# Attention stage of a four-layer kernel: two units' scores issued ahead of q, k and v of the second half, with maxima, reciprocals and the first half's sum reordered

### Which function is being tuned?

```python
def _mhsa(x, a_ng, a_nb, qkv_w, qkv_b, rel_w, out_w, out_b):
    B, T, D = x.shape                      # 4, 256, 64; H = 4 heads, hd = 16
    h = _ln(x, a_ng, a_nb)
    qkv = (h @ qkv_w.T + qkv_b).reshape(B, T, 3, H, hd)
    ...
    scores = jnp.einsum('bhqd,bhkd->bhqk', q, k) * hd ** (-0.5)
    ...
    attn = jax.nn.softmax(scores + bias[None], axis=-1)
    o = jnp.einsum('bhqk,bhkd->bhqd', attn, v).transpose(0, 2, 1, 3).reshape(B, T, D)
    return o @ out_w.T + out_b

x = x + _mhsa(_ln(x, g_mhsa, b_mhsa), ...)
x = x + _conv(_ln(x, g_conv, b_conv), ...)
```

### What was edited?

- TensorE issues the scores of units 0 and 1 between the transposes of half 1 and its q, k and v. Unit 1 no longer waits for half 1.
- PA and PB are then taken by scores, so q and k of half 1 go to PC, and v of half 1 to PD.
- VectorE takes the maxima of units 0 and 1 ahead of q, k and v of half 1, and the reciprocals of unit 0 between q and k.
- In later rounds the order is maxima of u, reciprocals of u-1, copy of u-2; it was maxima of u, copy of u-2, reciprocals of u.
- The ten unread matmuls ahead of unit 2's scores are gone; the others stay.
- For the last unit, GpSimd multiplies two of the four blocks and ScalarE the other two.
- The first half's output projection comes ahead of the transposes of unit 6; the first half's sum, and its moments, lie between the last units' operations. The second half's sum comes after the first half's second moments instead of ahead of its affine step.

```diff
@@ -410,7 +410,9 @@
 
                     for u in range(2 * B):
                         pool.wait_ge(sem("c_r"), u + 1)
-                        pool.tensor_tensor(c_p[:, u % 3], c_p[:, u % 3], c_r[:, u].unsqueeze(2).to_broadcast([P, 4, HW]), ALU.mult)\
+                        n = 4 if u < 2 * B - 1 else 2
+                        pool.tensor_tensor(c_p[:, u % 3, 0:n], c_p[:, u % 3, 0:n],
+                                           c_r[:, u, 0:n].unsqueeze(2).to_broadcast([P, n, HW]), ALU.mult)\
                             .then_inc(sem("c_p"), 1)
 
         @block.scalar
@@ -690,6 +692,11 @@
                                    bias=c_nmax[:, u, k:k + 1], accum_out=c_sum[:, u, k:k + 1]).then_inc(sem("c_exp"), 1)
                 if u >= 4 and u % 2 == 0:
                     attended(u // 2 - 2)
+            act.wait_ge(sem("c_r"), 2 * B)
+            for k in range(2, 4):
+                last = act.activation(c_p[:, (2 * B - 1) % 3, k], c_p[:, (2 * B - 1) % 3, k], ACT.Identity,
+                                      scale=c_r[:, 2 * B - 1, k:k + 1])
+            last.then_inc(sem("c_p_high"), 1)
             attended(B - 2)
             attended(B - 1)
 
@@ -1105,10 +1112,10 @@
                     step(dve.scalar_tensor_tensor(ln_aff[:, t], ln_mid[:, t], ln_r[:, r, t:t + 1], cst(b), ALU.mult, ALU.add))
                 settle()
 
-            def pair(src, g, b, late, r=0):
-
-
-                moments(src, 0, 0)
+            def pair(src, g, b, late, r=0, begun=False):
+
+                if not begun:
+                    moments(src, 0, 0)
                 centre(src, 0, g)
                 late[0]()
                 affine(0, r, b)
@@ -1156,23 +1163,6 @@
             feed_forward_sum(0, c_x[:, 0], 0)
 
             pair(c_x[:, 0], "c_mhsa_g", "c_mhsa_b", second_half(c_x[:, 0], lambda: feed_forward_sum(0, c_x[:, 0], 1)))
-            dve.wait_ge(sem("c_q_place"), 1)
-            dve.wait_ge(sem("c_k_place"), 1)
-            for h in range(2):
-                for i in range(2):
-                    dst, src, scale, place = ((c_q, PB, 1.0, c_q_place), (c_k, PC, cst("k_scale"), c_k_place))[i]
-                    dve.wait_ge(sem("c_qk_psum"), 2 * h + i + 1)
-                    dve.scalar_tensor_tensor(dst[:, columns(h)].rearrange("p (b l) -> p b l", l=HW),
-                                             src[:, columns(h)].rearrange("p (b l) -> p b l", l=HW),
-                                             scale, place[:].unsqueeze(1).to_broadcast([P, 2, HW]), ALU.mult, ALU.add)\
-                       .then_inc(sem("c_qk"), 1)
-                for i in range(2):
-                    dve.wait_ge(sem("c_v_psum"), 2 * h + i + 1)
-                    src, col = ((PD, h * 512), (PC, (1 - h) * 512))[i]
-                    last = dve.tensor_tensor(c_v[:, HALF * h + i:HALF * h + HALF:2], src[:, col:col + 2 * P].rearrange("p (t c) -> p t c", t=2),
-                                             cst("c_v_b").unsqueeze(1).to_broadcast([P, 2, P]), ALU.add)
-                last.then_inc(sem("c_v"), 1)
-
             def greatest(u):
                 dve.wait_ge(sem("c_scores"), u + 1)
                 dve.tensor_reduce(c_nmax[:, u], (PA, PB)[u % 2][:, :].rearrange("p (k j) -> p k j", k=4), AX.X, ALU.max,
@@ -1188,13 +1178,33 @@
                 dve.wait_ge(sem("c_exp"), 4 * u + 4)
                 dve.reciprocal(c_r[:, u], c_sum[:, u]).then_inc(sem("c_r"), 1)
 
-            for u in range(2 * B + 2):
-                if u < 2 * B:
-                    greatest(u)
-                if u >= 2:
-                    turned_probs(u - 2)
-                if u < 2 * B:
-                    parts_of_sum(u)
+            dve.wait_ge(sem("c_q_place"), 1)
+            dve.wait_ge(sem("c_k_place"), 1)
+            for h in range(2):
+                if h == 1:
+                    greatest(0)
+                    greatest(1)
+                for i in range(2):
+                    dst, scale, place = ((c_q, 1.0, c_q_place), (c_k, cst("k_scale"), c_k_place))[i]
+                    src = PC[:, i * 512:i * 512 + 512] if h else (PB, PC)[i][:, 0:512]
+                    if h == 1 and i == 1:
+                        parts_of_sum(0)
+                    dve.wait_ge(sem("c_qk_psum"), 2 * h + i + 1)
+                    dve.scalar_tensor_tensor(dst[:, columns(h)].rearrange("p (b l) -> p b l", l=HW),
+                                             src.rearrange("p (b l) -> p b l", l=HW),
+                                             scale, place[:].unsqueeze(1).to_broadcast([P, 2, HW]), ALU.mult, ALU.add)\
+                       .then_inc(sem("c_qk"), 1)
+                for i in range(2):
+                    dve.wait_ge(sem("c_v_psum"), 2 * h + i + 1)
+                    src, col = (PC if i == 1 and h == 0 else PD), (512 if i == 1 and h == 0 else i * 512)
+                    last = dve.tensor_tensor(c_v[:, HALF * h + i:HALF * h + HALF:2], src[:, col:col + 2 * P].rearrange("p (t c) -> p t c", t=2),
+                                             cst("c_v_b").unsqueeze(1).to_broadcast([P, 2, P]), ALU.add)
+                last.then_inc(sem("c_v"), 1)
+
+            for u in range(2, 2 * B):
+                greatest(u)
+                parts_of_sum(u - 1)
+                turned_probs(u - 2)
 
             def attention_sum(h):
                 dve.wait_ge(sem("c_att_psum"), h + 1)
@@ -1203,8 +1213,13 @@
                 residual_sum(dve.tensor_tensor(c_x[:, 1, half(h)], src, c_base[:, half(h)], ALU.add))
 
             attention_sum(0)
-
-            pair(c_x[:, 1], "c_conv_g", "c_conv_b", second_half(c_x[:, 1], lambda: attention_sum(1)))
+            parts_of_sum(2 * B - 1)
+            turned_probs(2 * B - 2)
+            moments(c_x[:, 1], 0, 0)
+            turned_probs(2 * B - 1)
+
+            pair(c_x[:, 1], "c_conv_g", "c_conv_b", (lambda: None, lambda: (attention_sum(1), moments(c_x[:, 1], 0, 1)),
+                                                     lambda: None), begun=True)
             dve.wait_ge(sem("cleared"), 4)
             margin = KC // 2
             for h in range(2):
@@ -1701,27 +1716,6 @@
             pe.wait_ge(sem("c_q_place"), 1)
             feed_forward(0, "f1")
 
-            keep_busy(PA[:, 512:1024], 14)
-            for h in range(2):
-                turn_normed(h, P)
-                keep_busy(PA[:, (1 - h) * 512:(1 - h) * 512 + 512], 3)
-                turned_out()
-                if h == 1:
-                    pe.wait_ge(sem("c_v"), 1)
-                for i, (dst, w) in enumerate(((PB, "c_w_q"), (PC, "c_w_k"))):
-                    rows = slice(C * i, C * i + C)
-                    pe.matmul(dst[:, columns(h)], cst(w, C * i, C * i + C), c_in[rows, columns(h)], start=True, stop=True)\
-                      .then_inc(sem("c_qk_psum"), 1)
-                if h == 1:
-                    pe.wait_ge(sem("c_qk"), 2)
-                for t in tiles(h):
-                    i = t % 2
-                    dst, col = ((PD, h * 512), (PC, (1 - h) * 512))[i]
-                    col += t % HALF // 2 * P
-                    last = pe.matmul(dst[:, col:col + P], c_in[C * i:C * i + C, t * P:(t + 1) * P], cst("c_w_v", C * i, C * i + C),
-                                     start=True, stop=True)
-                    if t % HALF >= 2:
-                        last.then_inc(sem("c_v_psum"), 1)
 
             def scores(u):
 
@@ -1729,8 +1723,6 @@
                 pe.wait_ge(sem("c_qk"), 2 if b < 2 else 4)
                 if u >= 2:
                     pe.wait_ge(sem("c_exp"), 4 * (u - 1))
-                elif u == 1:
-                    pe.wait_ge(sem("c_qk"), 4)
                 for k in (0, 2, 1, 3):
                     r = slice(32 * (2 * hp + k // 2), 32 * (2 * hp + k // 2) + 32)
                     last = pe.matmul((PA, PB)[u % 2][:, k * HW:(k + 1) * HW],
@@ -1738,12 +1730,37 @@
                                      start=True, stop=True)
                 last.then_inc(sem("c_scores"), 1)
 
+            keep_busy(PA[:, 512:1024], 14)
+            for h in range(2):
+                turn_normed(h, P)
+                keep_busy(PA[:, (1 - h) * 512:(1 - h) * 512 + 512], 3)
+                turned_out()
+                if h == 1:
+                    scores(0)
+                    scores(1)
+                    pe.wait_ge(sem("c_v"), 1)
+                for i, w in enumerate(("c_w_q", "c_w_k")):
+                    rows, dst = slice(C * i, C * i + C), (PC[:, i * 512:i * 512 + 512] if h else (PB, PC)[i][:, 0:512])
+                    pe.matmul(dst, cst(w, C * i, C * i + C), c_in[rows, columns(h)], start=True, stop=True)\
+                      .then_inc(sem("c_qk_psum"), 1)
+                for t in tiles(h):
+                    i = t % 2
+                    dst, col = (PC if i == 1 and h == 0 else PD), (512 if i == 1 and h == 0 else i * 512)
+                    col += t % HALF // 2 * P
```

(32 more changed lines are left out.)

### What does the profiler show before the change?

The page is one execution under the profiler, slowest core; times in us unless marked ns, Lnnn a source line. Parts: engine busy times, 40 slices in busy tenths (PEclk is TensorE's granted clock), DMA queues, the critical chain, the costliest instruction groups (busy, mean ns, idle before and its releaser), DMA issues.

```text
span 449.0 us, 5477 instructions
## 1 busy us (share of the span) xinstructions
PE 372.7 (83%) x1877; PEld 198.2 (44%) x1877; DVE 315.4 (70%) x683; ACT 185.4 (41%) x306; POOL 184.2 (41%) x130
## 2 busy tenths in 40 slices
PE   2889994895787767877879999987898798878994
PEld 1468873541232223333355444454565383534441
DVE  3485623569999989899975249867566899476275
ACT  3466444468765557566611001351653403611101
POOL 4575961005899999689853000130553000100000
PEclk9989996697799999999995999998799999979998
DMA  8700000000000000000000000000000000000001
GB/s 335 305 1 1 2 2 1 0 0 0 2 0 0 0 0 0 0 0 1 0 1 0 0 1 1 0 1 0 0 2 1 0 1 1 1 0 1 0 1 23
DMA packets 1464, 7.76 MB, mean 17 GB/s; under 512 B 288, under 2 KB 672, under 8 KB 928
## 3 DMA queue, kind: packets, MB, share of 16 engines
q1 hardware_dynamic: 1440, 7.45, 4.2%
HBM read 7.19 MB, written 0.26 MB: 17 GB/s over the span
## 4 chain that ended last, share of the span: by engine, by line
PE 27%; DVE 22%; ACT 4%; POOL 3%; issue 3%; DVEq 0%; POOLq 0%
PE psum_b L1514 4%; PE psum_a L1653 3%; PE psum_b L1653 3%; DVE ln_stats L873 3%; DVE room L1224 3%; POOL room L341 2%; PE psum_a L1591 2%; DVE ln_aff L1105 2%; DVE ln_mv L876 2%; ACT room L689 2%; DVE ln_mid L1098 2%; PE psum_c L1602 2%; DVE room L1080 2%; PE psum_d L1669 2%; PE psum_c L1669 2%
## 5 line engine op out<-in xcount | busy, mean ns | idle before, releaser
L341 POOL TENSOR_TENSOR room<-room 128x1024 f32<-128x1024 f32 x31 | 72.9, 2357 | 10.8 <-PE psum_b L1514 6.9
L1514 PE MATMUL psum_b<-room,pack_g 128*128 128x512 f32 x120 | 57.0, 599 | 7.3 <-POOL room L341 7.3
L1514 PEld LDWEIGHTS psum_b<-room,pack_g 128*128 128x128 f32 x120 | 22.0, 190 | 29.9 <-issue 18.1
L570 ACT ACTIVATE room<-room,m_a 128x1020 f32<-128x1020 f32 x28 | 31.9, 1139 | 6.5 <-DVE room L982 4.4
L272 POOL TENSOR_TENSOR room<-room 128x768 f32<-128x768 f32 x8 | 21.5, 2712 | 13.9 <-ACT room L458 5.6
L788 DVE TENSOR_TENSOR room<-room 128x1536 f32<-128x1536 f32 x8 | 22.4, 2852 | 3.2 <-PE psum_b L1321 3.2
L1602 PE MATMUL psum_c<-pack_low 128*128 128x512 bf16 x86 | 23.7, 426 | 0.0
L584 ACT ACTIVATE room<-psum_c 128x1024 f32<-128x1024 f32 x18 | 18.4, 1023 | 12.1 <-PE psum_c L1493 10.9
L426 ACT ACTIVATE ln_ve<-ln_mv,pack_gx 128x4 f32<-128x4 f32 x20 | 5.9, 297 | 41.2 <-DVE ln_mv L876 41.2
L413 POOL TENSOR_TENSOR room<-room,c_r 128x1024 f32<-128x1024 f32 x8 | 15.2, 1894 | 18.9 <-DVE c_r L1189 18.9
L578 ACT ACTIVATE room<-psum_c 128x1024 f32<-128x1024 f32 x14 | 14.3, 1024 | 19.6 <-PE psum_c L1487 19.6
(11 more groups left out here) (373 smaller groups left out, 872.7 us busy)
## 6 DMA issues: line engine op xcount, KB each, us to landing
pack_gc<-in_gc SPq DMA_DIRECT2D x1, 1593.0 KB, 13.7
pack_gm<-in_gm SPq DMA_DIRECT2D x1, 1196.0 KB, 10.4
pack_gm<-in_gm SPq DMA_DIRECT2D x1, 1192.0 KB, 16.1
pack_g<-in_g SPq DMA_DIRECT2D x1, 1151.5 KB, 6.4
pack_g<-in_g SPq DMA_DIRECT2D x1, 1012.0 KB, 8.1
pack_gx<-in_gx SPq DMA_DIRECT2D x1, 640.5 KB, 3.5
out<-room SPq DMA_DIRECT2D x2, 128.0 KB, 2.4
pack_low<-in_low SPq DMA_DIRECT2D x1, 224.0 KB, 8.1
```

Of the source, the lines that this page charges most:

```text
L341: pool.tensor_tensor(m_hc[:, k % 2], m_h[:, k % 2], m_cs[k], ALU.mult).then_inc(sem("m_hc"), 1)
L570: act.activation(m_da[:, d, k % 2].rearrange("p (b l) -> p b l", l=HW)[:, :, lo:hi], m_dt[:, d].rearrange("p (b l) -> p b l", l=HW)[:, :, ...
L1514: last = pe.matmul(PB[:, h * 512:(h + 1) * 512], ident, m_hc[:, slot, h * 512:(h + 1) * 512], start=first, stop=last_one, skip_group_check ...
```

### What were the times without the change?

| what | value |
|---|---|
| median of 3 runs | 449.6 us (446.74 to 454.42) |
| the profiled execution | 450.94 us, span 449.0 us, mean granted TensorE clock 0.927 |
| TensorE, VectorE, ScalarE, GpSimd busy in the span | 372.7, 315.4, 185.4, 184.2 us |
| first q, k of half 1 on TensorE | starts at 309.19 us |
| first maxima of a unit | start at 313.23 us |
| last copy of transposed probabilities | 343.57 to 344.79 us |
| sum of the second half behind attention | starts at 347.53 us |
| one maxima, one reciprocal, one copy of a unit on VectorE | 1.2, 0.18, 1.22 us |

### What was expected?

With the exponentials out of VectorE's loop, TensorE at 3.1 us a unit was to be the bound. The terms 1 + 2 + 0.5 + 0.5, about 4 us, took 449.6 to 445.6 us, range 440.5 to 450.5.

### What happened to the run time?

Run time went down by 0.71%.

The changed kernel takes 446.08 us in the median (444.05 to 451.75, 20 executions) against 449.98 us before (446.74 to 454.42, 20 executions). The ratio is 0.9929, with a 95% interval of 0.9903 to 0.9954: 0.7% or 3.2 us faster. Ratios are taken without the executions that ran over 1.5% longer than the fastest of their kernel, so they are not the quotients of the medians beside them. The profiled execution took 446.17 us, its span is 444.3 us (449.0 before), and its mean granted clock 0.929 (0.927).

What follows compares the result with a forecast made beforehand.

Steps and rivals of the forecast that it cites:

- the early start: Start of attention: unit 0's scores at about 308.4 us, not 312; first maxima some 3 us earlier, about 2 us gained.
- a new order of VectorE's steps in each round: Later rounds: exponentials leave VectorE's loop, TensorE becomes the bound; about 0.2 us a unit, about 1 us in all.
- a halved last multiplication: Last unit: halving GpSimd's 1.9 us saves about 0.9, the projection moved ahead gives some back; 0.5 us in the sum.
- the order of the sums at the end: End: affine step (0.88 us) and moments leave the path; inverse roots still wait for ScalarE's last copy; about 0.5 us.
- the stretch at the lower level: TensorE at 318 to 324 us, granted clock 0.58: may move without the ten unread matmuls, but hardly vanish.
- The way to a slower kernel: Fillers gone, scores placed at low clock: TensorE stays there two more units, each 2.4 us dearer, ending at 451 us.

### Why was the prediction right, and where its sum was not?

The prediction was 445.6 us, 4 us below the time before, in a range of 440.5 to 450.5. Measured were 446.08 against 449.98 us, ratio 0.9929. The total was right, in part by luck: two of its four terms were wrong in opposite directions. The four were 2 us for the early start, 1 for a new order of VectorE's steps in each round, 0.5 for a halved last multiplication and 0.5 for the order of the sums at the end. Distances below are counted within a trace, from the last normalise steps ahead of q, k and v of the second half to the first step (the first taps) of the convolution behind attention; this is called the stage. A unit is one image and two of its four heads; attention works through eight of them.

**The main cause is the early start of the scores of units 0 and 1.** It alone, without the new order and the new end, shortened the stage from 53.27 to 50.28 us. That is 2.99 us; the whole change brings 3.62 (49.65 us) in an execution in which TensorE's clock fell near q, k and v of half 1 as it did before. VectorE reaches the first maxima 4.54 us after those steps and not 7.23. Its work on q, k and v of half 1 then falls into the time in which it used to wait 2.00 us for the first exponentials; that wait is now 0.27 us. The prediction put 2 us on this. The mechanism was right and the size, by the traces, a third too small: it assumed that part would be lost ahead of the first copy of transposed probabilities, but that copy came at 11.98 us and not 14.95. The whole kernel's time shows 2 of these 3 us (below).

**The new order of maxima and reciprocals gained nothing; this step of the prediction failed.** It took the largest sum of busy time of one engine (TensorE, 3.1 us a unit) as the new bound and counted 1 us of gain. The prediction counted VectorE's and GpSimd's work too, but not the wait of one engine's step behind another unit's. In the trace a unit took 3.26 us after and 3.29 before. The bound is no single engine, but a chain through three: transposes 1.09, products with v 0.99, scores 1.09, then maxima about 1.14, reciprocals 0.18 and GpSimd's multiplication 1.90, with some 0.13 of handing over, 6.52 us for two units. The maxima are in it because the new order puts the reciprocals of the unit before behind them. With the rounds in the old order and the rest as in the changed kernel, the copy of unit 5 came at 29.19 us, the same as with the new order (29.19). Behind it the new order costs: the stage took 49.65 us with it and 49.19 without, and with the old end 50.83 and 50.28. So the term was not a gain of 1 us but a loss of about 0.5. Swapping unit 6's reciprocals ahead of unit 7's maxima gave back 0.19 us of it; the rest goes with unit 7's reciprocals standing behind the first half's sum, which is read from traces and was not tried alone.

**The end was sized right.** The prediction had 0.5 us for halving the last multiplication and 0.5 for the moved sums. Putting the old end back moved the last copy from 34.69 to 35.15 us and the taps from 49.65 to 50.83: 0.46 us up to the last copy and another 0.72 behind it. Halving the multiplication and moving the sums were not tried apart.

**The clock.** The prediction expected little back from the stretch at the lower level, and none came: 0.58 of full clock at 318 to 324 us before, 0.59 after. The way to a slower kernel that it named was two more units at the lower clock once the unread matmuls were gone, 2.4 us each, ending at 451 us (from its own 445.6 that adds up to 450.4). In the changed kernel this didn't happen: the stretch at the lower clock came 3 us earlier and was as long as before. With only those ten matmuls taken out of the kernel before, it did begin 3 us earlier and last 3 us longer, but the stage took 53.34 us for 53.27: TensorE was busy for only 1.45 of the 3 us in which it began, and the lower clock cost next to nothing there. Filling TensorE's new idle time behind q, k and v of half 1 with unread matmuls wasn't tried.

**From the stage to the whole kernel.** Single executions fall into groups by mean granted clock: of the kernel before, those at 0.931 took 448.7 to 450.0 us and those at 0.916 took 453.4 to 453.7; of the changed kernel, those at 0.936 took 443.8 to 445.2 and those at 0.921 took 448.5 to 449.7. Such a step is larger than the whole change. A straight line with one slope for the 130 executions whose clock is on record and an offset for each kernel (my estimate; 0.31 us for each 0.001 of clock, 0.6 us of scatter) gives at 0.930: before 449.8, without the ten matmuls 449.5, early start alone 447.8, old end 447.4, changed 446.3, swapped 445.8, old round order 444.9. That is the order of the stage lengths (53.3, 53.3, 50.3, 50.8, 49.7, 49.5, 49.2) but for the early start alone and the old end. The line takes the clock's effect to be the same in all kernels, and a kernel has a share in its own mean clock, so it orders them and proves nothing. For the early start alone the plain ratio was 0.9997, but it set executions at a mean clock of 0.927 against executions of the kernel before at 0.932. All executions of both, at 0.927 and 0.926, differ by 2.2 us in the mean (448.69 and 450.90), the line shows 2.0 us, and the stage 3.0; where that 1 us lies stays open. The changed kernel's ratio was 0.9929 in one set of executions and 0.985 in another: that spread is larger than any term of the sum.

The Trainium skill, page "TensorE: Matmul & The Clock Gate", section "Part 1: The HAM clock gate", says that the part at the lower clock at a kernel's start is "run-variable" for one and the same kernel. The traces here show the like in the middle of a kernel: two executions of the changed kernel had the stage at 49.02 and 49.65 us, one with q, k and v of half 1 at full clock (1.00), the other on the lower level (0.50).

### What carries over to other kernels?

The bound of a pipelined loop isn't the busiest engine's sum: write down the chain that one unit hands to the next, with each engine's program order in it, and look for a step that waits behind another unit's work. A short step that releases a slow engine (here a reciprocal of 0.18 us ahead of a multiplication of 1.90) belongs ahead of a long one that nobody waits for yet, unless it would hold that one back. The gain can be small: here the swap brought the reciprocal 1.00 us forward and the end of the stage 0.19. When whole-run times spread by more than the effect, count from the last common point of the traces to the next one, and before two medians are compared, look at the clocks of the executions that went into them.

### What did the runs show that was not expected?

The time at which the same, unchanged work ahead of the stage was done differed between the profiled executions by 5 us, from 304.41 to 309.40 us, more than the whole change is worth.

The fall of TensorE's clock near q, k and v of half 1 came in seven of eight traces and was missing in one, the first of the changed kernel: 1.00 from 309 to 312 us, where the kernel before had 0.50. What TensorE did ahead of it doesn't tell the two apart. In both traces of the changed kernel it ran the same transposes and three unread matmuls, then stood idle for 0.37 us and began the early scores; in the first the clock stayed at the full level (2.4 GHz), in the second it was 0.50 (1.2 GHz) from 3.0 to 6.0 us behind the last normalise. In the trace without the fall the stage was 0.63 us shorter.
